# A graph-attention layer: SyncE's move table read in bytes, four double steps at a time, with deeper rings for positions and q

## The diff under test

SyncE's table `moves` is kept in bytes, the row of a step holds the store that falls into the same pass of SyncE's loop, and one read of 24 registers serves four passes. q blocks lie in a ring of eight in place of four, loaded seven steps ahead in place of three; positions lie in a ring of four in place of two. The accumulators keep a ring of four, so there are two tables of slots, in bytes. To make room, the row of block numbers and one bias row are moved into the first stage's working memory. Cut to its core:

```diff
-SLOTS = 4
+SLOTS, RSLOTS = 8, 4
+LOCS = 4
+ROUND = 4
 AHEAD = SLOTS - 1
+TURNS = -(-(STEPS + LAG + 2) // ROUND) * ROUND
...
-        R = sb("R", [P, SLOTS, W])
+        R = sb("R", [P, RSLOTS, W])
         qr = sb("qr", [P, SLOTS, PARTS, D], bf16)
-        locb = sb("locb", [P, 2, 4 * P], bf16)
+        locb = sb("locb", [P, LOCS, 4 * P], bf16)
-        blk_row = sb("blk_row", [1, TROWS], i32)
-        slots = sb("slots", [1, STEPS], i32)
-        moves = sb("moves", [1, STEPS, 6], i32)
+        qslots = sb("qslots", [1, STEPS], u8)
+        rslots = sb("rslots", [1, STEPS], u8)
+        moves = sb("moves", [1, TURNS, 6], u8)
...
-                regs = [sp.alloc_register(f"sp_move{n}") for n in range(6)]
+                regs = [sp.alloc_register(f"sp_move{n}") for n in range(6 * ROUND)]
                 tops = (BLOCKS - 1, SLOTS - 1, 1)
                 for it in range(STEPS + LAG + 2):
-                    s, r = it, it - LAG - 1
+                    s, r, at = it, it - LAG - 1, it % ROUND * 6
+                    if it % ROUND == 0:
+                        sp.load(regs, moves[0:1, it:it + ROUND].rearrange("a r n -> a (r n)"))
                     if s < STEPS:
-                        sp.load(regs[0:3], moves[0:1, s, 0:3])
-                        blk, slot, new = (sp.snap(x, min_val=0, max_val=top) for x, top in zip(regs[0:3], tops))
+                        blk, slot, new = (sp.snap(x, min_val=0, max_val=top) for x, top in zip(regs[at:at + 3], tops))
                         wait(sp, s_qx, s)
...
-                    if it % 2 == 0 and it // 2 + 2 < STEPS // 2:
-                        c = it // 2 + 2
-                        wait(sp, s_oh, 2 * (c - 1))
+                    if it % 2 == 0 and it // 2 + LOCS < STEPS // 2:
+                        c = it // 2 + LOCS
+                        wait(sp, s_oh, 2 * (c - LOCS + 1))
                         load_loc(sp, c)
...
                     if r >= 0 and r < STEPS:
-                        sp.load(regs[3:6], moves[0:1, r, 3:6])
-                        blk, slot, done = (sp.snap(x, min_val=0, max_val=top) for x, top in zip(regs[3:6], tops))
+                        blk, slot, done = (sp.snap(x, min_val=0, max_val=top) for x, top in zip(regs[at + 3:at + 6], (BLOCKS - 1, RSLOTS - 1, 1)))
                         wait(sp, s_acc, r + 1)
...
-                        slot[:] = load8(pe, regs, slots, s)
+                        slot[:] = load8(pe, regs, qslots, s, SLOTS - 1)
...
-                            slot = load8(dve, regs, slots, r)
-                        if r >= SLOTS:
-                            wait(dve, s_rst[r % SLOTS], 16 * (r // SLOTS))
+                            slot = load8(dve, regs, rslots, r, RSLOTS - 1)
+                        if r >= RSLOTS:
+                            wait(dve, s_rst[r % RSLOTS], 16 * (r // RSLOTS))
```

More of the change, by code:

```diff
@@ L50, in program @@
 def program(nc, a, out):
-    f32, bf16, i32 = mybir.dt.float32, mybir.dt.bfloat16, mybir.dt.int32
+    f32, bf16, i32, u8 = mybir.dt.float32, mybir.dt.bfloat16, mybir.dt.int32, mybir.dt.uint8
     ALU, ACT, AX = mybir.AluOpType, mybir.ActivationFunctionType, mybir.AxisListType
@@ L67, in wait, with load8 @@
                 eng.nop(nofuse=True)
-    def load8(eng, regs, table, at):
+    def load8(eng, regs, table, at, top):
         n = min(8, STEPS - at)
         eng.load(regs[:n], table[0:1, at:at + n])
-        return [eng.snap(r, min_val=0, max_val=SLOTS - 1) for r in regs[:n]]
+        return [eng.snap(r, min_val=0, max_val=top) for r in regs[:n]]
     def dram(name, shape, dt):
@@ L102, in program @@
         w2 = sb("w2", [P, FC, D])
-        gain = sb("gain", [P, 5, D])
+        gain = sb("gain", [P, 4, D])
         idx = sb("idx", [P, 3, J], i32)
@@ L144, in program @@
         q_left = part(D)
-        row_f = part(2 * TROWS)
+        row_f = part(5 * TROWS)
+        blk_row = row_f[0:1, 2 * TROWS:3 * TROWS].bitcast(i32)
+        b2_row = part(D)
         rows_f = part(GROUPS * 3 * TE)
@@ L177, in program @@
         s_idx = [sem(f"index_columns_in{i}") for i in range(3)]
-        s_loc = [sem(f"loc_in{i}") for i in range(2)]
+        s_loc = [sem(f"loc_in{i}") for i in range(LOCS)]
         s_mask = [sem(f"batch_masks_in{i}") for i in range(2)]
@@ L200, in load_loc @@
         def load_loc(sp, c):
-            sp.dma_start(locb[:, c % 2], loc_d[c * 4 * P:(c + 1) * 4 * P].rearrange("(a w) -> a w", a=1)
-                         .to_broadcast([P, 4 * P])).then_inc(s_loc[c % 2], 16)
+            sp.dma_start(locb[:, c % LOCS], loc_d[c * 4 * P:(c + 1) * 4 * P].rearrange("(a w) -> a w", a=1)
+                         .to_broadcast([P, 4 * P])).then_inc(s_loc[c % LOCS], 16)
         def load_masks(sp, b):
@@ L243, in _ @@
                         for n, name in enumerate(("ln1_g", "ln1_b", "ln2_g", "ln2_b", "b2")):
-                            sp.dma_start(gain[:, n], a[name].to_broadcast([P, D])).then_inc(s_wC, 16)
+                            sp.dma_start(b2_row if n == 4 else gain[:, n], a[name].to_broadcast([P, D])).then_inc(s_wC, 16)
                     if t == 8:
@@ L257, in _ @@
                         sp.wait_ge(s_tst, 80)
-                        sp.dma_start(blk_row[:], blk_d.rearrange("(a s) -> a s", a=1)).then_inc(s_tld, 16)
+                        sp.dma_start(blk_row, blk_d.rearrange("(a s) -> a s", a=1)).then_inc(s_tld, 16)
                         sp.dma_start(keep_t[:], keep_d[0:STEPS].rearrange("(a s) -> a s", a=1)
@@ L267, in _ @@
                             load_idx(sp, b)
+                        for c in range(LOCS):
+                            load_loc(sp, c)
                         for b in range(2):
-                            load_loc(sp, b)
                             load_masks(sp, b)
-                        sp.wait_ge(s_qst[0], 32)
-                        sp.wait_ge(s_qst[1], 16)
+                        for i in range(2):
+                            sp.wait_ge(s_qst[i], 16 * ((AHEAD + 1 - i) // 2))
                         sp.dma_start(qr[:, 0:AHEAD], q_d[0:AHEAD].rearrange("b p k n -> p b k n")).then_inc(s_q0, 16)
@@ L353, in _ @@
                 nc.gpsimd.memset(row_f, 0.0)
+                nc.gpsimd.memset(moves[:], 0)
                 nc.gpsimd.memset(rt_f, 0.0).then_inc(s_pc, 1)
@@ L380, in _ @@
                         pool.wait_ge(s_wC, 16 * 8)
-                        nc.gpsimd.tensor_tensor(gain[:, 1], gain[:, 1], gain[:, 4], ALU.add).then_inc(s_obs, 1)
+                        nc.gpsimd.tensor_tensor(gain[:, 1], gain[:, 1], b2_row, ALU.add).then_inc(s_obs, 1)
                         pool.wait_ge(s_obs, 1)
@@ L471, in _ @@
                 brow, same = row_f[0:1, 0:TROWS], row_f[0:1, TROWS:2 * TROWS - 1]
-                link(dve, v.tensor_copy(brow, blk_row[:]))
+                qslot, rslot = (row_f[0:1, n * TROWS:(n + 1) * TROWS].bitcast(i32) for n in (3, 4))
+                link(dve, v.tensor_copy(brow, blk_row))
                 link(dve, v.tensor_tensor(same, brow[:, 1:TROWS], brow[:, 0:TROWS - 1], ALU.is_equal))
[L474 to L478, removed]
+                v.tensor_single_scalar(qslot, blk_row, SLOTS - 1, ALU.bitwise_and)
+                link(dve, v.tensor_single_scalar(rslot, blk_row, RSLOTS - 1, ALU.bitwise_and))
+                v.tensor_copy(qslots[:], qslot[:, 0:STEPS])
+                v.tensor_copy(rslots[:], rslot[:, 0:STEPS])
+                for n, (at, change, late_by, table) in enumerate(((AHEAD, AHEAD - 1, 0, qslot), (0, 0, LAG + 1, rslot))):
+                    to = moves[:, late_by:late_by + STEPS]
+                    v.tensor_scalar_min(to[:, :, 3 * n], brow[:, at:at + STEPS], float(BLOCKS - 1))
+                    v.tensor_copy(to[:, :, 3 * n + 1], table[:, at:at + STEPS])
+                    v.tensor_scalar(to[:, :, 3 * n + 2], same[:, change:change + STEPS], -1.0, 1.0,
                                     ALU.mult, ALU.add).then_inc(s_moves, 1)
@@ L510, in program @@
         s_pv, s_acc = sem("step_summed"), sem("step_added")
-        s_rst = [sem(f"block_stored{i}") for i in range(SLOTS)]
+        s_rst = [sem(f"block_stored{i}") for i in range(RSLOTS)]
         LAST = STEPS + LAG + 1
@@ L551, in _ @@
                     if r >= 0 and r < STEPS:
-                        sp.load(regs[3:6], moves[0:1, r, 3:6])
-                        blk, slot, done = (sp.snap(x, min_val=0, max_val=top) for x, top in zip(regs[3:6], tops))
+                        blk, slot, done = (sp.snap(x, min_val=0, max_val=top) for x, top in zip(regs[at + 3:at + 6], (BLOCKS - 1, RSLOTS - 1, 1)))
                         wait(sp, s_acc, r + 1)
                         sp.dma_start(a_d[ds(blk, 1)].rearrange("b p w -> (b p) w"), R[:, ds(slot, 1)].rearrange("p a w -> p (a w)"),
-                                     cond=done).then_inc(s_rst[r % SLOTS], 16)
+                                     cond=done).then_inc(s_rst[r % RSLOTS], 16)
                 for n in range(SLOTS):
                     sp.wait_ge(s_q[n], 16 * (STEPS // SLOTS))
```

(7 more changed lines are left out.)

## What the kernel has to compute

```python
q = (h @ Wq).reshape(n, H, DK)
k = (h @ Wk).reshape(n, H, DK)
v = (h @ Wv).reshape(n, H, DK)
e = jnp.einsum('ehd,ehd->eh', k[src], q[dst]) / np.sqrt(DK).astype(np.float32)
m = jax.ops.segment_max(e, dst, num_segments=n)
ex = jnp.exp(e - m[dst])
z = jax.ops.segment_sum(ex, dst, num_segments=n)
attn = ex / z[dst]
a = jax.ops.segment_sum(attn[:, :, None] * v[src], dst, num_segments=n)
o = a.reshape(n, DM) @ Wo
x = _layernorm(h + o, ln1_g, ln1_b)
f = jax.nn.relu(x @ W1 + b1) @ W2 + b2
return _layernorm(x + f, ln2_g, ln2_b)   # then x + this, normed once more
```

## Where the time went without the edit

| what | before |
|---|---|
| time, median of 3 runs | 2737.42 us (2735.39 to 2749.3) |
| profiled execution: time, span | 2742.63 us, 2740.8 us |
| granted TensorE clock, mean | 0.979 |
| PE busy | 2458.4 us (90%) |
| DVE busy | 2130.5 us (78%) |
| ACT busy | 1845.7 us (67%) |
| POOL busy | 1710.5 us (62%) |

### Profiler output for the unedited kernel

One profiled execution on the slowest core, in us unless ns is written; L12 is line 12 of the kernel. 1 busy time (PEld: TensorE's weight loads), 2 busy tenths in 40 slices (PEclk: granted clock), 3 DMA queues, 4 the chain that ended last, 5 costly groups with the idle time before them and its releaser, 6 DMA issues. The chain is left out here.

```text
span 2740.8 us, 52316 instructions
## 1 busy us (share of the span) xinstructions
PE 2458.4 (90%) x9682; PEld 1438.2 (52%) x9682; DVE 2130.5 (78%) x4316; ACT 1845.7 (67%) x10551; POOL 1710.5 (62%) x1651
## 2 busy tenths in 40 slices
PE   8999999788898898889888998889889986999997
PEld 3444444345555555555555555555555554555554
DVE  5114222399999899889989998999989984999997
ACT  1111111288998899789988998899989983544443
POOL 3001000288888788778878887888878862566665
PEclk9999999999999999999999999999999999999999
DMA  4444332498898898788878888888889861344442
GB/s 172 163 104 168 120 118 115 172 316 280 285 294 277 271 298 285 247 267 278 289 253 279 290 289 272 275 285 286 292 263 294 288 226 54 120 127 123 123 129 89
DMA packets 250169, 608.21 MB, mean 222 GB/s; under 512 B 56179, under 2 KB 92147, under 8 KB 249758
## 3 DMA queue, kind: packets, MB, share of 16 engines
q0 software_dynamic: 130960, 435.20, 46.6%
q1 hardware_dynamic: 117774, 167.97, 20.5%
q10 hardware_dynamic: 1152, 2.10, 0.2%
HBM read 735.92 MB, written 176.96 MB: 333 GB/s over the span
## 5 line engine op out<-in xcount | busy, mean ns | idle before, releaser
L573 POOL DMA_INDIRECT ring<-kv_tab,idx x880 | 911.2, 1035 | 213.8 <-issue 165.0
L665 PE MATMUL ps_a<-ring,oht 128*128 128x260 f32 x3520 | 884.3, 395 | 104.5 <-DVE R L802 71.8
L713 ACT ACTIVATE ring<-ring 128x64 f32<-128x64 f32 x3520 | 844.6, 242 | 129.6 <-DVE ring L736 123.4
L665 PEld LDWEIGHTS ps_a<-ring,oht 128*128 128x128 f32 x3520 | 652.3, 193 | 348.3 <-issue 255.8
L615 PE MATMUL ps_qx<-qr,oh 128*128 x2640 | 664.8, 389 | 132.7 <-DMA qr<-q_d 87.5
L688 ACT ACTIVATE ring<-ring,wts 128x65 f32<-128x65 f32 x2640 | 673.7, 335 | 0.0
L713 ACT ACTIVATION_READ_ACCUMULATOR ring<-ring 128x1 f32 x3520 | 660.2, 188 | 0.0
L736 DVE TENSOR_TENSOR ring<-ps_qx,ring 128x1024 f32<-128x1024 f32 x440 | 533.2, 1212 | 56.0 <-PE ps_qx L615 41.8
L594 POOL TENSOR_TENSOR ring<-ring,wts 128x520 f32<-128x520 f32 x440 | 471.1, 1071 | 143.0 <-DVE oht L729 114.0
L615 PEld LDWEIGHTS ps_qx<-qr,oh 128*128 128x128 bf16 x2640 | 257.9, 101 | 410.6 <-issue 187.8
L802 DVE SCALAR_TENSOR_TENSOR R<-R,keep_t,ps_a 128x520 f32 x440 | 328.8, 747 | 81.3 <-issue 38.0
(11 more groups left out here) (150 smaller groups left out, 2428.0 us busy)
## 6 DMA issues: line engine op xcount, KB each, us to landing
qr<-q_d SPq DMA_DIRECT2D x440, 384.0 KB
a_d<-R SPq DMA_DIRECT2D x440, 260.0 KB
locb<-loc_d SPq DMA_DIRECT2D x220, 128.0 KB
kv_tab<-ring SPq DMA_DIRECT2D x49, 516.0 KB, 2.7
ring<-in_x SPq DMA_DIRECT2D x98, 256.0 KB, 2.7
q_d<-ring POOLq DMA_DIRECT2D x49, 384.0 KB, 2.6
ring<-kv_tab,idx POOLq DMA_INDIRECT x880
ring<-a_d SPq DMA_DIRECT2D x49, 260.0 KB, 3.5
```

The source lines that it names most:

```text
L573: pool.indirect_dma_start(out=row_at(n), out_offset=None, in_=kv_tab, in_offset=bass.IndirectOffsetOnAxis(ap=idx[:, b % 3, n % J:n % J + 1 ...
L665: ins = nc.tensor.matmul(ps_a[:, n, 0:W // 2], oht[:, u % 2, i, :], vv[:, i, 4 * n:4 * n + 4, :].rearrange("p h d -> p (h d)"), start=(i = ...
L713: ins = nc.scalar.activation(prod, prod, ACT.Copy, accum_out=est[:, s // G % 2, h, j + i:j + i + 1])
```

## Measured

Faster: a run takes 3.0% less time than it did.

| what | before | after |
|---|---|---|
| time, median | 2743.36 us (4 runs, 2735.39 to 2749.68) | 2658.89 us (4 runs, 2657.99 to 2661.61) |
| span of the profiled execution | 2740.8 us | 2659.8 us |
| last add to an accumulator begins | 2298.6 us | 2214.3 us |
| granted TensorE clock, mean | 0.979 | 0.989 |

The ratio is 0.9695, with a 95% interval from 0.9662 to 0.9729: the kernel is 84.5 us faster. (The runs of before that were taken beside it are included, hence 2743.36 in place of 2737.42.) SyncE's first read of the edge loop begins at 526.1 us in both kernels, and the loop's last add comes 84.3 us earlier, so the whole gain lies in that loop.

The account below looks back on a forecast made before the run. It took the edge loop to be bound by VectorE's work plus waits from SyncE's late queue. 82.6 us of waits, less a tenth and added row operations, gave 2737 - 77 = 2660 us, 2620 to 2705 in 8 of 10 cases.

Parts of the forecast that it names:

- The loop is VectorE's work plus the waits that reach it from SyncE's late queue: Edge loop: VectorE, fullest at 180.4 of 200 us, waits 41.4 us for q and 41.2 us ahead of the one-hot compare.
- A read is mostly fixed cost: SyncE's table reads in the edge loop: one of 24 registers costs 2 to 3 us per four steps, against 8 x 1.2.
- 82.6 us of VectorE's waits can go: Edge loop: VectorE's waits of 41.4 and 41.2 us go, plus a little of its wait for the summed step.
- the tenth taken off: Edge loop: a tenth of the saved waits turns up at ScalarE and TensorE, nearly as full as VectorE; 77 us remain.
- The 2 to 3 us allowed for added row operations: Ahead of the edge loop: the few added row operations cost 2 or 3 us at most.
- The other side: Edge loop: 24-register read takes 9.7 us, delaying stores and VectorE's accumulator slots; about 2770 us; slower by over 0.5%: 0.06.
- Two equal halves: Edge loop, forecast for small reads with the q ring alone: each ring gives its own half, so 2695 to 2720 us.

## Review

### Why the prediction was right in its sum and wrong in one step

The main cause of the gain is the lead of the loads, not the reading of the table. With SyncE's two small reads put back and the deeper rings kept, the kernel took 2660.9 us, against 2658.9 for the whole change and about 2742 before. With the one read of 24 registers kept and the rings put back to four q blocks and two positions, it took 2823.9 us, 82 us slower than before; the byte tables are in that figure too, and how much of it is theirs was not tried.

Point by point:

- *The loop is VectorE's work plus the waits that reach it from SyncE's late queue.* Right. VectorE's waits for q (41.4 us) and ahead of the one-hot compare (41.2 us) went to 0.4 us and to none, and the last add of the loop came 84.3 us earlier, as much as the kernel gained (84.5 us). In a long stall of before, SyncE's queue was held from 1391.5 to 1397.5 us by mask and reset transfers, issued a q block at 1401.02, and TensorE started on it at 1406.88. The Trainium skill, Perfetto Trace Analysis, section DMA Instruction — HWDGE (DVE, Sync), says that the time the profiler shows for such an instruction leaves out the moving of the data. The trace agrees: that issue is shown with 0.39 us, and the matmul that waited for it began 5.86 us after the issue.
- *A read is mostly fixed cost, so one of 24 registers takes 2 to 3 us per four steps in place of 8 x 1.2.* This step failed. The read took 5.04 us, 0.21 us a register, where a read of three took 0.67, 0.22 a register; the 1.2 us that I took for a read held 0.67 us of reading and 0.5 of other register work. Four passes spent 5.4 us on reads before and 5.04 after, so the queue was not relieved. My evidence was VectorE's idle time ahead of the add (19.9 us over 51 waits). It was not the read's: the instruction right behind the read is the rescale, which did not wait at all in the kernel before, as the 0.6 us of the read were hidden. It was a wait for TensorE, as far as the trace shows: 49 of the 51 adds began 0.19 to 0.21 us after TensorE had ended the matmuls of the summed step, like the adds whose wait the profile puts down to TensorE. 41 of the 51 are the third add after a rescale; why TensorE is late there stays open. The Trainium skill, Runtime: NRT & Kernel Launch, section Instruction fetch mechanics, puts register loads at about 200 ns a register even in bulk. SyncE's 0.21 us a register agrees, though the page speaks of loads from HBM; VectorE's read of eight words, 0.6 us or 0.075 a register, does not, and there the measurement decides.
- *82.6 us of VectorE's waits can go, with a tenth off for waits that turn up at ScalarE and TensorE.* The sum held (77 us forecast, 84.5 measured), but that it came within 2 us of the measured time is partly luck, as two misses nearly cancelled and the kernel before, with its later runs, came out 6 us higher than the 2737 it was reckoned from. VectorE's wait for the summed step gave 24 us (26.5 to 2.6), where the 77 us leave about 5 for it: 20 of its 21 waits stood within 8 us behind matmuls of TensorE that had waited for q, so it hung on the late queue too. Against that, 27 us of waits turned up on VectorE, where the tenth taken off was 8; 18.0 of them are ahead of the rescale: the byte tables made VectorE's read of eight slots 1.83 us in place of 0.60. With that one table back in words the kernel took 2642.9 us, 16 us less. The 2 to 3 us allowed for added row operations did not show: the loop's first read begins at 526.1 us in both kernels.
- *The other side: the read's cost grows with its registers, and the time is about 2770 us.* Its condition came true, at half the price a register (5.04 us, not 9.7; 8 x 1.2 is 9.6). Its result did not: it had VectorE wait for free accumulator slots, and the waits for a store came to 3.9 us in the loop. Nor do the waits for q and positions come back, with the loads seven and six steps ahead. Where the rings stay shallow the kernel is slower than that forecast of 2770 us, at 2823.9 us, but by another way: VectorE waits 53.0 us for q and 63.6 ahead of the compare, and 2.1 for a store. With the long read and only one of the rings deepened the kernel took 2750.9 us (q) and 2810.0 us (positions), so there both rings were needed.
- *Two equal halves.* The sum of 41.4 and 41.2 suggested that each ring gives half. With small reads, the q ring alone took the kernel to 2684.4 us, about 60 of the 84 us; the positions' ring added 20 to 24 to it.

### What to carry to other kernels

Where one queue issues everything in program order, any instruction that holds it for long (here a burst of mask loads, about 6 us, or one long register read, 5 us) made all later loads late in this kernel. Deeper rings for what the queue feeds took that out here (eight q blocks for four, four positions for two; depths between were not tried), and under the long read one ring alone was not enough. Before batching reads into registers, look at what a read of each size takes in the trace: one long read that costs as much as the short ones gained nothing here (2658.9 us with it, 2660.9 with the short ones). Idle time belongs to the first instruction behind the suspected cause; check that it is that instruction that waits. A wait that the profile puts down to "issue" may still be one for another engine: compare where it ends with the end of the work that the instruction needs.

### What the runs showed of the hardware that was not expected

- The reads into registers of SyncE cost by the register: 0.67 us for three words, 0.65 us for three bytes, 5.04 us for 24 bytes.
- Eight consecutive 32-bit words into eight registers took 0.60 us on VectorE and 0.59 us on TensorE in the kernel before; eight such values in bytes took 1.83 and 1.93 us. Why three words cost SyncE as much a register as bytes do was not tried, nor was a read of 24 words.
- After 5.25 us without a matmul TensorE's granted clock was 0.50 (1.2 GHz) from 1406.8 to 1409.7 us, and six matmuls took 2.74 us in place of 1.46. Late q thus cost TensorE more than the wait itself.
